# Attention and FFN on eight cores: v's third part moved between q's halves, and steps 12 and 13 put in another order

## The chip, the cores and the metric

The kernel runs on all 8 cores of one Trainium2 chip. Every core computes its own part of the output from its own inputs, and no core waits for another. The time is the device time of one execution in microseconds, that of the slowest core. Five engines of a core take part: TensorE (PE, the matmuls), VectorE (DVE), ScalarE (ACT), GpSimd (POOL) and SyncE (SP), which issues all DMA transfers. Each works through its instructions in the order in which they are written, and waits only at semaphores.

## The reference

One transformer layer: attention with rotary position embedding over 2 sequences of 1024 tokens with 512 features, 32 query heads in 8 groups that share keys and values, then a sum, a layer norm, a feed-forward part with a sparse mixture of low-rank experts, and another sum and layer norm. Cut to the attention, which is where the change lies:

```python
q = (hidden_states @ Wq.T).reshape(B, S, H, D).transpose(0, 2, 1, 3)
k, v = ...                     # the same with Wk and Wv, KV = 8 heads
q = q * cos + _rotate_half(q) * sin
k = k * cos + _rotate_half(k) * sin
scores = jnp.einsum('bhqd,bhkd->bhqk', q, k) / jnp.sqrt(D)
band = jnp.abs(i - j) < WINDOW            # 128: near tokens are masked out
scores = jnp.where(band[None, None], -jnp.inf, scores)
attn = jax.nn.softmax(scores, axis=-1)
out = jnp.einsum('bhqk,bhkd->bhqd', attn, v)
return out.transpose(0, 2, 1, 3).reshape(B, S, H * D) @ Wo.T
```

## The kernel before

Each core owns two tiles of 128 query tokens (`I = 2`) of one sequence and sees all 1024 keys of it, of which seven tiles of 128 (`TV = 7`) are not masked out as a whole. It goes through `G = 8` groups of 4 query heads. A step `s` (0 to 15) is one group with one query tile.

All products are made with split operands: a number is stored as a high part (a cast to fp32r) and a low part (the number less its high part, again fp32r), and a product takes three matmuls, high by high, high by low and low by high. So each weight, each q, k and v and each tile of probabilities needs a cast and a subtraction. The casts (`*_high`) are ScalarE's. The subtractions (`split`, `qk_low`, `moved_low`, `p_low`, `o_low`, `v_low`) are shared out between GpSimd and VectorE.

The opening (before step 0) projects the first k (`project(0)`, `project(1)`), the first q in two halves (`project(2)`, `project(3)`), the next k (`project(4)`, `project(5)`) and four parts of v (`project_v(0)` to `project_v(3)`). A projection `r` of q or k goes on through VectorE's `times_tables(r)` (a product with cos, two with sin), a rope sum `rotated(r)` (on VectorE or GpSimd), ScalarE's cast `qk_high(r)`, and `qk_low(r)`. The sin products of `r` wait until the sum of `r - 1` is done, since they write the same buffer. The scores of step 0, head 1 go into the PSUM bank of q's second half, and so wait for `times_tables(3)`.

Within a step, TensorE computes the scores of the next step (`scores(s + 1, h)`), the output product of the step before (`times_wo(s - 1)`), projections for later groups, and the product of the probabilities with v. The probabilities must be turned for that. In steps 1 to 12 (`MOVED_STEPS`) VectorE turns blocks of 32 and the DMA moves them; ScalarE then casts the seven moved tiles (`moved_high(s, 0)` to `moved_high(s, 6)`), and the low parts follow, tiles 1, 3 and 5 on VectorE and tiles 0, 2, 4 and 6 on GpSimd (`moved_low`). TensorE takes them with `high_times_v` (two matmuls) and `low_times_v` (one). Step 12 is the last moved step (`last` in the code of GpSimd and ScalarE, `not more` in VectorE's). From step 13 on (`light_step`) no group is left to project, and TensorE turns the tiles itself (`turn_p`), with a cast `p_high` on ScalarE, a subtraction `p_low` on VectorE and `times_v` for each.

The order of the work on every engine is written out by hand, for each kind of step. Weights are loaded by SP into two staging buffers in turn; a load waits for the split of the weight before the last in the list. `masks_by_key(14)` builds the mask of step 14 in the cos table once that part of the table is out of use; `step_splits[12]` holds the two halves of wo of group 6 and the last wk.

Of the kernel before, what the change touches and what calls it, by code (L numbers as in the profile page):

```python
# [37 lines left out]
def attention_ffn(nc, xT, x, wq, wk, wv, wo, b_base, b_router, cosT, sinT, edges, inv_ranks, out):  # L38
# [106 lines left out]
    with ctx:  # L145
# [317 lines left out]
        def _(pool):  # L463
# [84 lines left out]
            split(*split_order[3])  # L548

# [35 lines left out]
            def even_step(s):  # L585
                todo, last = list(step_splits[s]), s == MOVED_STEPS[-1]
                split(*todo.pop(0))
                qk_low(step_rope(s, 0))
                if last:
                    masks_by_key(s + 2)  # L590
                else:
                    split(*todo.pop(0))
                moved_low(s, POOL_LOWS[0])
                moved_low(s, POOL_LOWS[1])
                if not last:
                    rotated(step_rope(s, 1))
                    split(*todo.pop(0))
                moved_low(s, POOL_LOWS[2])
                if last:
                    rotated(step_rope(s, 1))  # L600
                moved_low(s, POOL_LOWS[3])
                qk_low(step_rope(s, 1))
                for w in todo:
                    split(*w)
# [54 lines left out]
        def _(pe):  # L659
# [266 lines left out]
            project(3)  # L926
            pe.wait_ge(rope_sin, 1)
            project_v(2)
            scores(0, 0)
# [98 lines left out]
            def light_step(s):  # L1028
# [23 lines left out]
                turn_p(s, 4)  # L1052
                times_v(s, 3)
                if more:
                    times_wo(s - 1)
# [38 lines left out]
        def _(act):  # L1094
# [170 lines left out]
            def even_step(s):  # L1265
# [16 lines left out]
                if not last:  # L1282
                    split_high(*todo.pop(0))
                norm(s + 1, 1)
                moved_high(s, 5)
                norm(s + 1, 2)
                moved_high(s, 6)
# [5 lines left out]
                for w in todo:  # L1293
                    split_high(*w)
# [33 lines left out]
            def light_step(s):  # L1328
# [5 lines left out]
                p_high(s, 1)  # L1334
                if more:
                    exp(s + 1, 0)
# [43 lines left out]
        def _(dve):  # L1380
# [210 lines left out]
            rotated(1)  # L1591
# [50 lines left out]
            def even_step(s):  # L1642
# [10 lines left out]
                times_tables(step_rope(s, 1))  # L1653
                add_y(s - 1)
                moved_low(s, VECTOR_LOWS[0])
# [8 lines left out]
                if more:  # L1664
                    times_tables(step_rope(s + 1, 0))
                o_low(s)
# [31 lines left out]
            def light_step(s):  # L1698
# [14 lines left out]
                if more:  # L1713
                    invert(s + 1, 1)
                    mask_max(s + 1, 2)
                else:
                    add_y(s - 1)
                    stats_1(0)
# [123 lines left out]
```

## Time and profile before

| | us |
|---|---|
| median of 3 runs | 398.35 (397.9 to 407.84) |
| profiled execution, device time | 399.46 |
| its span, slowest core | 397.6 |
| busy in the span: PE, DVE, POOL, ACT | 381.3, 316.5, 278.7, 263.6 |
| DMA, mean rate | 126 GB/s |

The span runs from the first to the last instruction of the slowest core. A row of a timeline gives the start, the duration, the engine, the line of the code, the operation, what it writes and reads, the shapes and how many instructions of a kind follow one another; in brackets stands how long the engine had been idle before, and which instruction ended the wait. Matmuls are pipelined, so the durations of matmuls overlap; the distance of two starts tells the pace. "L515" is line 515 of the code.

### The profile page before, as it was taken

The numbers are of one execution on the slowest core, as the hardware profiler recorded it, in microseconds if no ns is written. First come the engines' busy times: TensorE is split into PE (matmuls) and PEld (weight loads), VectorE is DVE, ScalarE is ACT, GpSimd is POOL, SyncE is SP. The second block draws the span as 40 slices with busy tenths as digits, with TensorE's granted clock in tenths as the row PEclk, the third lists the DMA queues.
The fourth block names the chain that finished last, engine by engine and source line by source line (L and its number), as shares of the span: only waits on it lengthen the run. The fifth ranks groups of instructions, "written<-read, shape, count | busy, mean of one in ns | idle before, by whom it ended". The sixth has DMA issues, their size and how long they took to land.

```text
span 397.6 us, 6128 instructions; the slowest of 8 cores (392.6 to 397.6 us)
## 1 busy us (share of the span) xinstructions
PE 381.3 (96%) x2111; PEld 326.3 (82%) x2111; DVE 316.5 (80%) x570; ACT 263.6 (66%) x424; POOL 278.7 (70%) x241
## 2 busy tenths in 40 slices
PE   8979999998999999999999999999899989999995
PEld 3878898886888988898988888888789877887895
DVE  2589897869797989899897979798779966776644
ACT  3443757656878859595959686776859596676321
POOL 2081747777797969877898878786888889477700
PEclk9989999999999999999999999999999998999998
DMA  7951121672737283746456472636365730430001
GB/s 162 311 188 53 61 71 59 183 188 69 187 112 186 102 195 111 187 127 144 147 156 163 134 208 87 160 98 154 123 175 163 178 88 0 134 107 0 2 0 54
DMA packets 19167, 49.96 MB, mean 126 GB/s; under 512 B 4416, under 2 KB 4928, under 8 KB 19136
## 3 DMA queue, kind: packets, MB, share of 16 engines
q1 hardware_dynamic: 19136, 49.57, 44.9%
q8 instruction: 17, 0.28, 0.3%
q14 instruction: 14, 0.11, 0.1%
HBM read 27.01 MB, written 0.52 MB: 69 GB/s over the span
## 4 chain that ended last, share of the span: by engine, by line
PE 41%; DVE 19%; ACT 10%; POOL 8%; SPq 7%; issue 7%; DMA 6%; ACTq 0%; DVEq 0%
SPq L419 7%; DVE p L1478 4%; ACT p L1122 4%; PE ps_s L662 3%; DVE p_lo L1482 3%; PE ps_s L664 3%; PE ps_s L663 3%; DMA stage<-in_wq 3%; POOL p_lo L515 3%; DVE p L1460 3%; PE ps_r L662 2%; PE ps_r L664 2%; PE ps_r L663 2%; ACT pM_hi L1145 2%; DMA p<-p 2%
## 5 line engine op out<-in xcount | busy, mean ns | idle before, releaser
L1122 ACT ACTIVATE p<-p,neg_max 128x896 f32<-128x896 f32 x64 | 66.6, 1041 | 26.9 <-DVE neg_max L1463 26.5
L515 POOL TENSOR_TENSOR p_lo<-p,pM_hi 128x512 fp32r<-128x512 f32 x48 | 65.6, 1385 | 13.8 <-ACT pM_hi L1145 13.8
L1478 DVE STREAM_TRANSPOSE p<-p 128x896 f32<-128x896 f32 x48 | 51.7, 1093 | 4.0 <-ACT p L1128 3.9
L1128 ACT ACTIVATE p<-p,row_inv 128x896 f32<-128x896 f32 x52 | 52.5, 1036 | 1.1 <-DVE row_inv L1468 1.1
L1460 DVE CUSTOM_DVE_ANT_0 p<-ps_s,mask 128x896 f32<-128x896 f32 x48 | 51.9, 1081 | 1.0 <-PE ps_s L664 0.8
L1145 ACT CAST pM_hi<-p 128x512 fp32r<-128x512 f32 x84 | 47.4, 612 | 6.1 <-DMA p<-p 6.1
L662 PE MATMUL ps_s<-k_hi,q_hi 128*128 128x448 f32 (+2 forms) x128 | 47.9, 375 | 0.2
L663 PE MATMUL ps_s<-k_lo,q_hi 128*128 128x448 f32 (+2 forms) x128 | 47.3, 369 | 0.0
L664 PE MATMUL ps_s<-k_hi,q_lo 128*128 128x448 f32 (+2 forms) x128 | 47.2, 369 | 0.0
L1482 DVE TENSOR_TENSOR p_lo<-p,pM_hi 128x512 fp32r<-128x512 f32 x36 | 45.7, 1271 | 1.5 <-ACT pM_hi L1145 1.5
L491 POOL TENSOR_TENSOR rope_a<-rope_a,rope_s 128x512 f32<-128x512 f32 x27 | 37.5, 1390 | 13.0 <-DVE rope_s L1414 13.0
L476 POOL TENSOR_TENSOR wq_lo<-stage,wq_hi 128x512 fp32r<-128x512 f32 x18 | 23.3, 1297 | 27.3 <-ACT wq_hi L1176 27.1
L809 PE MATMUL ps_o<-p_lo,v_hi 128*128 128x512 f32 x84 | 31.5, 417 | 4.7 <-POOL p_lo L515 3.4
L803 PE MATMUL ps_o<-pM_hi,v_hi 128*128 128x512 f32 x84 | 34.3, 409 | 0.8 <-ACT pM_hi L1145 0.7
L804 PE MATMUL ps_o<-pM_hi,v_lo 128*128 128x512 f32 x84 | 34.1, 406 | 0.0
L662 PE MATMUL ps_r<-x_hi,wq_hi 128*128 128x256 f32 x112 | 32.0, 285 | 0.6 <-DVE rope_s L1414 0.6
L664 PE MATMUL ps_r<-x_hi,wq_lo 128*128 128x256 f32 x112 | 31.7, 283 | 0.0
L663 PE MATMUL ps_r<-x_lo,wq_hi 128*128 128x256 f32 x112 | 31.6, 283 | 0.0
L1149 ACT CAST oT_hi<-ps_o 128x512 fp32r<-128x512 f32 x15 | 8.8, 585 | 33.4 <-PE ps_o L809 32.1
L1468 DVE RECIPROCAL row_inv<-row_sum 128x1 f32<-128x1 f32 x64 | 9.8, 156 | 24.1 <-ACT p L1122 23.9
L504 POOL TENSOR_TENSOR q_lo<-rope_a,q_hi 128x512 fp32r<-128x512 f32 x14 | 19.8, 1417 | 11.7 <-ACT q_hi L1108 11.7
L662 PEld LDWEIGHTS ps_s<-k_hi,q_hi 128*128 128x128 f32 x128 | 24.1, 188 | 4.3 <-DVE q_lo L1437 0.6
(300 smaller groups left out, 1154.8 us busy)
## 6 DMA issues: line engine op xcount, KB each, us to landing
p<-p SPq DMA_DIRECT2D x192, 112.0 KB, 2.3
stage<-in_wq SPq DMA_DIRECT2D x18, 512.0 KB, 3.4
stage<-in_wo SPq DMA_DIRECT2D x16, 512.0 KB, 3.8
stage<-in_wk SPq DMA_DIRECT2D x8, 256.0 KB, 2.9
stage<-in_wv SPq DMA_DIRECT2D x4, 512.0 KB, 3.4
p<-in_xT SPq DMA_DIRECT2D x4, 256.0 KB, 5.6
p<-in_xT SPq DMA_DIRECT2D x2, 512.0 KB, 9.0
stage<-in_wv SPq DMA_DIRECT2D x2, 256.0 KB, 7.5
```

The costliest lines, as they stand in the source:

```text
L491: nc.gpsimd.tensor_tensor(rope_a[:, r % 2, :], rope_a[:, r % 2, :], rope_s[:], ALU.add)\
L515: nc.gpsimd.tensor_tensor(raw_tile(s, t, p_lo), raw_tile(s, t), high_tile(t).bitcast(F32), ALU.subtract).then_inc(pM_split, 1)
L662: nc.tensor.matmul(out_, a_hi, b_hi, start=first, stop=False)
L663: nc.tensor.matmul(out_, a_hi, b_lo, start=False, stop=False)
L664: return nc.tensor.matmul(out_, a_lo, b_hi, start=False, stop=last)
L803: nc.tensor.matmul(out_bank(s), v_hi[v], hi, start=t == 0, stop=False)
L1122: nc.scalar.activation(row(s, h), row(s, h), ACT.Exp, bias=neg_max[:, s % 2, h:h + 1], scale=SCALE, accum_out=row_sum[:, s % 2, h:h + 1]). ...
L1128: nc.scalar.activation(row(s, h), row(s, h), ACT.Copy, scale=row_inv[:, s % 2, h:h + 1]).then_inc(normed_last, 1)
L1145: nc.scalar.copy(high_tile(t), raw_tile(s, t)).then_inc(pM_hi_done, 1)
L1460: nc.vector.tensor_tensor_reduce(row(s, h), *tiles, 1.0, MASKED, ALU.add, ALU.max, row_max[:, j, h:h + 1]).then_inc(masked, 1)
L1478: nc.vector.transpose(row(s, h), row(s, h)).then_inc(blocks_turned, 1)
L1482: nc.vector.tensor_tensor(raw_tile(s, t, p_lo), raw_tile(s, t), high_tile(t).bitcast(F32), ALU.subtract).then_inc(pM_split_last, 1)
```

## The change

In the opening, `project_v(2)` goes ahead of `project(3)`, so v's third part lies between q's halves on TensorE, and `rotated(1)` goes from VectorE to GpSimd, behind the split of q's second half. In step 12, GpSimd builds the mask of step 14 and does q's low part ahead of the split of wo, and its four low parts of the moved tiles in a row, with the rope sum behind them. ScalarE casts moved tiles 5 and 6 ahead of two norms, and leaves the casts of wo's second half and of the last wk to step 13, behind the casts of its first two tiles. VectorE does its first low part ahead of the rope products, and its sum into y behind the last low part. In step 13, TensorE's `times_wo(12)` goes ahead of `times_v(13, 3)`. In steps 13 and 14 a maximum on VectorE goes ahead of a reciprocal.

```diff
             rotated(0)
             split(*split_order[3])
+            rotated(1)
...
             def even_step(s):                     # GpSimd
                 todo, last = list(step_splits[s]), s == MOVED_STEPS[-1]
-                split(*todo.pop(0))
-                qk_low(step_rope(s, 0))
                 if last:
                     masks_by_key(s + 2)
-                else:
+                    qk_low(step_rope(s, 0))
+                    split(*todo.pop(0))
+                else:
+                    split(*todo.pop(0))
+                    qk_low(step_rope(s, 0))
                     split(*todo.pop(0))
...
                 moved_low(s, POOL_LOWS[2])
+                moved_low(s, POOL_LOWS[3])
                 if last:
                     rotated(step_rope(s, 1))
-                moved_low(s, POOL_LOWS[3])
...
             project(2)
-            project(3)
             pe.wait_ge(rope_sin, 1)
             project_v(2)
+            project(3)
...
                 turn_p(s, 4)                      # TensorE, light_step
+                if more and has_moved(s - 1):
+                    times_wo(s - 1)
                 times_v(s, 3)
-                if more:
+                if more and not has_moved(s - 1):
                     times_wo(s - 1)
...
                 moved_high(s, 4)                  # ScalarE, even_step
-                if not last:
+                if last:
+                    moved_high(s, 5)
+                    moved_high(s, 6)
+                    norm(s + 1, 1)
+                    norm(s + 1, 2)
+                else:
                     split_high(*todo.pop(0))
-                norm(s + 1, 1)
-                moved_high(s, 5)
-                norm(s + 1, 2)
-                moved_high(s, 6)
+                    norm(s + 1, 1)
+                    moved_high(s, 5)
+                    norm(s + 1, 2)
+                    moved_high(s, 6)
...
                 o_high(s)
-                for w in todo:
-                    split_high(*w)
...
                 p_high(s, 1)                      # ScalarE, light_step
+                if has_moved(s - 1):
+                    for w in step_splits[s - 1][1:]:
+                        split_high(*w)
...
             qk_low(0)                             # VectorE, opening
-            rotated(1)
             rope(2)
...
                 invert(s + 1, 2)                  # VectorE, even_step
-                times_tables(step_rope(s, 1))
-                add_y(s - 1)
-                moved_low(s, VECTOR_LOWS[0])
+                if more:
+                    times_tables(step_rope(s, 1))
+                    add_y(s - 1)
+                    moved_low(s, VECTOR_LOWS[0])
+                else:
+                    moved_low(s, VECTOR_LOWS[0])
+                    times_tables(step_rope(s, 1))
...
                 moved_low(s, VECTOR_LOWS[2])
                 if more:
                     times_tables(step_rope(s + 1, 0))
+                else:
+                    add_y(s - 1)
...
                 if more:                          # VectorE, light_step
+                    mask_max(s + 1, 2)
                     invert(s + 1, 1)
-                    mask_max(s + 1, 2)
```

## Rows read from the trace of the kernel before

**Rows 1.** The page's part 1: busy us, share of the span, instructions.
```profile
PE 381.3 (96%) x2111; PEld 326.3 (82%) x2111; DVE 316.5 (80%) x570; ACT 263.6 (66%) x424; POOL 278.7 (70%) x241
```
**Rows 2.** Comparison of the cores: span and mean granted clock of TensorE.
```profile
core 1: 397.6 us, clock 0.989
...
core 4: 396.5 us, clock 1.000
```
**Rows 3.** Timeline of TensorE on core 1, step 12 into 13.
```profile
326.04 0.50 PE L809 MATMUL ps_o<-p_lo,v_hi 128*128 128x512 f32 x1 [1.75 <-POOL p_lo L515]
...
332.70 0.60 PE L767 MATMUL ps_t<-ident,p 128*128 128x128 f32 x4
```
**Rows 4.** Timeline of TensorE on core 4, the same stretch.
```profile
324.96 0.50 PE L809 MATMUL ps_o<-p_lo,v_hi 128*128 128x512 f32 x1 [1.75 <-POOL p_lo L515]
...
331.60 0.60 PE L767 MATMUL ps_t<-ident,p 128*128 128x128 f32 x4
```
**Rows 5.** Timeline of TensorE on core 1, the opening.
```profile
23.46 0.58 PE L662 MATMUL ps_s<-x_hi,wq_hi 128*128 128x256 f32 x1 [2.23 <-POOL wq_lo L477]
...
30.82 0.28 PE L662 MATMUL ps_m<-wv_hi,x_hi 128*128 128x256 f32 x1
...
33.70 0.40 PE L662 MATMUL ps_s<-k_hi,q_hi 128*128 128x512 f32 x1
...
35.13 0.50 PE L662 MATMUL ps_s<-k_hi,q_hi 128*128 128x512 f32 x1
```
**Rows 6.** Timeline of TensorE on core 4, the opening.
```profile
25.25 0.39 PE L662 MATMUL ps_s<-x_hi,wq_hi 128*128 128x256 f32 x1 [1.10 <-POOL wq_lo L477]
...
34.24 0.50 PE L662 MATMUL ps_s<-k_hi,q_hi 128*128 128x512 f32 x1 [0.53 <-DVE rope_s L1414]
```
**Rows 7.** Timeline of GpSimd on core 1, step 12.
```profile
319.86 1.29 POOL L476 TENSOR_TENSOR wo_lo<-stage,wo_hi 128x512 fp32r<-128x512 f32 x1 [3.50 <-ACT wo_hi L1176]
...
322.36 1.30 POOL L504 TENSOR_TENSOR q_lo<-rope_a,q_hi 128x512 fp32r<-128x512 f32 x1
323.59 0.64 POOL L567 MEMSET cos_sb<- 128x640 bf16 x1
...
324.71 4.21 POOL L515 TENSOR_TENSOR p_lo<-p,pM_hi 128x512 fp32r<-128x512 f32 x3
328.88 1.73 POOL L491 TENSOR_TENSOR rope_a<-rope_a,rope_s 128x512 f32<-128x512 f32 x1
```
**Rows 8.** Timeline of ScalarE on core 1, step 12 into 13.
```profile
322.48 1.66 ACT L1145 CAST pM_hi<-p 128x512 fp32r<-128x512 f32 x3 [0.28 <-DMA p<-p]
...
329.02 1.04 ACT L1128 ACTIVATE p<-p,row_inv 128x896 f32<-128x896 f32 x1
...
333.38 1.05 ACT L1176 CAST wo_hi<-stage 128x1024 fp32r<-128x1024 f32 x1
```
**Rows 9.** Timeline of VectorE on core 1, step 11 (first row) and step 12.
```profile
306.71 0.64 DVE L1482 TENSOR_TENSOR p_lo<-p,pM_hi 128x512 fp32r<-128x512 f32 x1
...
323.86 0.69 DVE L1409 TENSOR_TENSOR rope_a<-ps_r,cos_sb 128x512 f32<-128x512 f32 x1 [1.45 <-PE ps_r L664]
...
326.61 1.17 DVE L1482 TENSOR_TENSOR p_lo<-p,pM_hi 128x512 fp32r<-128x512 f32 x1
...
327.78 3.38 DVE L1482 TENSOR_TENSOR p_lo<-p,pM_hi 128x512 fp32r<-128x512 f32 x2
```
**Rows 10.** Timeline of TensorE on core 1, step 13, output product of step 12.
```profile
344.88 1.07 PE L831 MATMUL ps_m<-wo_hi,oT_lo 128*128 128x512 f32 x4
```
**Rows 11.** Timeline of VectorE on core 1, the opening.
```profile
27.59 0.77 DVE L1423 TENSOR_TENSOR rope_a<-rope_a,rope_s 128x512 f32<-128x512 f32 x1
...
32.97 0.68 DVE L1409 TENSOR_TENSOR rope_a<-ps_s,cos_sb 128x512 f32<-128x512 f32 x1
```
**Rows 12.** Timeline of GpSimd on core 1, the opening.
```profile
27.07 0.75 POOL L553 TENSOR_SCALAR p<-p 128x128 bf16<-128x128 f32 x1
```
**Rows 13.** Windows on core 1, step 12: stretch, length, busy us, granted clock, DMA.
```profile
327.00:331.00 4.00, 4.00 (x13) 3.07 (x12) 4.00 (x4) 3.42 (x6) 4.00 (x4) 0.57 0.00 0
```

## The prediction

> **What bounds the kernel now.** I read the page's part 1 first, then the comparison of the cores, then the timeline of TensorE for its gaps, and last the timelines of the engines that TensorE waited for in those gaps. Part 1 says that TensorE is busy for 96% of the span [rows 1]. The reader is to see that there is little to win anywhere: 397.6 - 381.3 = 16.3 us of this core's span are not matmul time. An edit that doesn't remove matmuls can only shorten waits of TensorE. The comparison of the cores shows how much of the time is luck of one core: core 1 sets the span with 397.6 us, core 4 follows with 396.5 [rows 2], and the other six are faster.
>
> The diff touches two of the gaps. One is step 12. There the matmul of the first low part (low_times_v(12, 0)) starts at 326.04 after 1.75 us without work, released by GpSimd's subtraction, and the step's last matmul is followed by the turn of step 13 at 332.70 [rows 3]. Core 4 shows the same stretch: 1.75 us of idle, and 331.60 - 324.96 = 6.64 us from that matmul to the turn, against 332.70 - 326.04 = 6.66 on core 1 [rows 3, 4]. The other is the opening, where core 1 stood 2.23 us before q's first half and core 4 stood 1.10 us before q's second half [rows 5, 6].
>
> **Step 12: what moves, and what it is worth.** On GpSimd the low parts of step 12 stand behind a split of wo, the low part of q (322.36, 1.30 us), and the new mask by key (323.59 to 324.71, 1.12 us) [rows 7]. After the change q's low part and the mask are issued ahead of the split. The cast that q's low part needs was done long before: it ran at 322.36 without a wait, directly behind the split. The mask needs only k's last rope product, which VectorE finished in step 11. GpSimd stands idle for 3.50 us ahead of that split, waiting for its cast [rows 7], so both fit there at no cost, and if that cover were gone they would cost their 2.4 us again. The split then ends at 322.36 as now and GpSimd is free for low parts.
>
> ScalarE's first cast of a moved tile starts at 322.48, when the DMA of p has landed, and three of them take 1.66 us, so the first ends near 323.06, the third at 324.14 [rows 8]. That becomes the limit for tile 0: GpSimd works from 323.06 to about 324.4. Now it ends at 324.71 + 4.21 / 3 = 326.1. TensorE would reach that matmul at 326.04 - 1.75 = 324.29, so almost all of the first wait goes.
>
> What is late next? Low parts 1, 3 and 5 are VectorE's. Now rope's products (323.86, three instructions of 0.7) and a sum into y stand ahead of part 1, which runs at 326.61 for 1.17 us, parts 3 and 5 at 327.78 for 3.38 [rows 9]. After the change part 1 goes first. Tile 1 is cast by 323.6, and the subtraction takes 1.2 beside GpSimd's: until about 324.9. The rope products take 2.1, until 327.0, part 3 then 1.2 to 1.7, until 328.2 to 328.7, part 5 the same again, until 329.6 to 330.1. The sum into y is put behind them. On ScalarE the casts of tiles 5 and 6 move ahead of two norms: tile 6 is now cast just ahead of the last norm, until about 329.1 [rows 8], and without two norms of 1.04 us before it until about 327.1. GpSimd does parts 0, 2, 4 and 6 in a row, at 4.21 / 3 = 1.4 each, from 323.06 until 328.7, or 329.2 with a wait for a cast between, and the rope sum, which now stands ahead of part 6 (328.88, 1.73 us [rows 7]), follows. So VectorE's part 5 ends last, at 329.6 to 330.1. Two low matmuls at 0.24 us each follow (part 5 and part 6). The turn of step 13 comes at 330.1 to 330.6. It also waits for the last norm of ScalarE, which ends at 330.06 today [rows 8] and should end there again, since ScalarE does the same work in another order. Take 330.5: 332.70 - 330.5 = **2.2 us** won. The bounds: if all of VectorE's three parts take 1.7 us, the turn comes at about 331.4, gain 1.3. If nothing interferes, the norm holds it at 330.2, gain 2.5.
>
> The interference is the uncertain size. The row shows the same VectorE subtraction at 0.64 us in one place and at 3.38 / 2 = 1.69 in another, where GpSimd's takes 1.73 instead of 1.30 [rows 7, 9]. The Trainium skill (SBUF — State Buffer, Who interferes with whom) states that a VectorE instruction with two SBUF inputs and a GpSimd instruction that reads SBUF exclude each other, the later one blocking fully. That speaks against putting low parts of both engines in a row. If the seven parts never overlap, they end at 323.06 + 4 x 1.30 + 3 x 0.64 = 330.2 and the turn follows one matmul later, a gain of 2.3 us; if they don't disturb each other, the norm binds and the gain is 2.5. Both lie inside the bounds above, and the trace with its 1.69 and 1.73 is nearer to the first.
>
> **Step 13.** The casts of wo's second half (333.38, 1.05 us) and of the next wk go from ahead of ScalarE's first high part to behind its second [rows 8]. They delay the exponentials of step 14 instead. That is at most 2 x 1.05 = 2.1 us and at least nothing. I take nothing: the output matmuls of step 12 (twelve of about 0.23 us; their last four start at 344.88 [rows 10]) are put ahead of the fourth value product, and these 2.7 us cover its cast and subtraction. GpSimd's split of wo starts when the cast is done, needs twice 1.3 us, and must now be ready 0.7 us sooner, by the three matmuls of that value product. The two exchanged VectorE instructions (a maximum ahead of a reciprocal) cost no work. No DMA is moved in SP's queue; the loads that wait for these splits come about 1 us later and have their data used a step later.
>
> **The opening.** Two effects of opposite sign. VectorE loses one rope sum, 0.77 us at 27.59 [rows 11]; GpSimd gets it. GpSimd's split of q's second half ended at 27.07, where its mask building began [rows 12], so the sum runs there for about 1.3 us, until 28.35, just when VectorE's ended (28.36). The next rope's sin products wait for it, so VectorE gains up to 0.75 us, and GpSimd's masks start 1.3 us later with several us to spare. Scores (0, 1) now wait for VectorE's products of q's second half: on core 4 they start at 34.24 after 0.53 of idle [rows 6]. Where that chain is the limit the change is worth **-0.75 us**, and v's third part fills the 1.10 us before q's second half.
>
> On core 1 it is different. There q's halves follow each other, and v's third part takes 30.82 to 33.70, 24 matmuls at 0.12 us [rows 5]. After the change q's second half ends where v's part ends now: 33.70 - 0.12 + 0.28 = 33.86. The products of that half took from 32.97 to the release of scores (0, 1) at 35.13, 2.16 us [rows 5, 11]. So these scores start at 33.86 + 2.16 = 36.02, **0.9 us** later. More than that it can't be, since nothing else stands ahead of those products. So the opening is worth -0.75 to +0.9 us, by the core.
>
> **Sum.** The profiled execution took 399.46 us with a span of 397.6: 1.86 us lie around the span. Core 1: 397.6 - 2.2 + 0.9 = 396.3. Core 4: 396.5 - 2.2 - 0.75 = 393.55. The same execution would take 396.3 + 1.86 = 398.2, a gain of 1.3. The median of the runs, 398.35, is 1.1 below the profiled one. From it the change gives 397.05 where the slowest core is like core 1, and 395.4 where it is like core 4. Cores of the first kind win less, so they will be the slowest more often: I take **396.6**.
>
> **Rivals.**
> - *The opening wins on the slowest core too* and step 12 gives its full 2.5 us: 398.35 - 2.5 - 0.75 = 395.1. For it: core 4's gap. Against: core 1 is the slowest here.
> - *The wait goes over to VectorE's low parts* and step 12 gives only 1.3: with the +0.9 of the opening, 397.95. For it: the 1.69 us rows.
> - *The clock takes it.* Between 327 and 331 core 1 was granted 0.57 of full speed, so mostly the lower of the two levels (1.2 GHz), after it had stood for 1.75 us; core 4 was granted 1.000 throughout [rows 2, 13]. It cost nothing, since both take the same 6.65 us [rows 3, 4]. With the waits gone it would show: 4 us at 0.57 hold 1.7 us of work less than 4 us at 1.00, so 398.35 - 1.3 + 1.7 = 398.75. Against it: a shorter wait ahead of these matmuls.
> - *Slower than before:* the moved casts delay the exponentials of step 14, ScalarE's high parts queue behind these, and TensorE waits for the third one. At the price of both casts, 2.1 us, core 1's gain of 1.3 turns into a loss of 0.8: 399.15. It decides once TensorE waits more than 1.3 us in step 13. Against it: today all high parts of step 13 stand behind the same casts, and the step runs without a large gap.
> - *No effect:* the moved tiles land too late for any order to matter: 398.35. Against it: GpSimd starts part 0 some 1.65 us after its cast is done.
>
> **How the numbers follow.** Forecast 0.58 (its own range 395.8 to 397.4), opening wins 0.14, VectorE's low parts 0.14, clock 0.05, slower 0.06, no effect 0.03. The range 394.7 to 398.7 holds all but parts of the outermost cases, and the spread of the runs (397.9 to 399.5) is of the same size. Faster or slower by over 2% (8 us, about what a measurement of this kernel can tell from no change) would need more than all gaps that the diff touches: 0.01 and 0.02; within 2%: 0.97.
>
> **What would show it.** In the new profile the first low matmul of step 12 should wait less than 0.5 us, the longest wait there should be for VectorE's part 3 or 5, and the time from the first high matmul of step 12 to the turn of step 13 should be 2.2 us shorter on every core. Step 13 should show no new gap above 0.5 us. In the opening, scores (0, 1) should wait for rope's products on a core like core 1 by about 1 us. I am wrong if step 12 is no shorter, if the casts of step 13 open a gap, or if the opening loses on all cores.

## The result, and the profile after

The changed kernel takes 395.89 us (395.49 to 396.61, four runs) against 398.31 for the kernel before, measured beside it. The ratio is 0.9949 with a 95% interval of 0.9931 to 0.9967, so it is 1.3 to 2.7 us faster, well inside 2%. The profiled execution took 396.61 us with a span of 394.8, so 1.81 us lie around the span, as 1.86 did before.

The page of the changed kernel, part 1 [rows 1]: busy time, share of the span, instructions.

```profile
span 394.8 us, 6127 instructions; the slowest of 8 cores (390.3 to 394.8 us)
PE 379.2 (96%) x2111; PEld 325.0 (82%) x2111; DVE 312.5 (79%) x569; ACT 263.1 (67%) x424; POOL 280.2 (71%) x242
```

TensorE still sets the time; 394.8 - 379.2 = 15.6 us of this core's span are without matmul, where it was 16.3 on another core. The comparison of the cores [rows 2] gives core 2 as the slowest; most rows below are from it:

```profile
core 2: 394.8 us, clock 0.993
```

**Step 12.** The timeline of TensorE on core 2, from the first low matmul of step 12 to the turn of step 13 [rows 3, 4]:

```profile
324.62 0.51 PE L812 MATMUL ps_o<-p_lo,v_hi 128*128 128x512 f32 x1 [0.37 <-POOL p_lo L515]
...
328.28 0.73 PE L812 MATMUL ps_o<-p_lo,v_hi 128*128 128x512 f32 x2 [0.28 <-DVE p_lo L1493]
...
329.97 0.74 PE L812 MATMUL ps_o<-p_lo,v_hi 128*128 128x512 f32 x2 [0.49 <-DVE p_lo L1493]
330.55 0.60 PE L770 MATMUL ps_t<-ident,p 128*128 128x128 f32 x4
```

The first wait is 0.37 us instead of 1.75 (0.11 to 0.56 on the eight cores, 1.49 to 1.79 before). The later ones, 0.28 and 0.49, are for VectorE's parts 3 and 5, as the prediction had it. The reason stands on the other three engines. GpSimd on core 2 [rows 7]:

```profile
321.09 1.30 POOL L477 TENSOR_TENSOR wo_lo<-stage,wo_hi 128x512 fp32r<-128x512 f32 x1
323.28 6.09 POOL L515 TENSOR_TENSOR p_lo<-p,pM_hi 128x512 fp32r<-128x512 f32 x4 [0.89 <-ACT pM_hi L1150]
329.33 1.72 POOL L491 TENSOR_TENSOR rope_a<-rope_a,rope_s 128x512 f32<-128x512 f32 x1
```

VectorE on core 2 [rows 9]:

```profile
323.75 1.36 DVE L1493 TENSOR_TENSOR p_lo<-p,pM_hi 128x512 fp32r<-128x512 f32 x1 [1.40 <-ACT pM_hi L1150]
...
327.25 2.67 DVE L1493 TENSOR_TENSOR p_lo<-p,pM_hi 128x512 fp32r<-128x512 f32 x2
329.84 0.68 DVE L1504 TENSOR_TENSOR y<-ps_m,y 128x512 f32<-128x512 f32 x1
```

GpSimd now waits 0.89 us for the first cast, where it had the mask and q's low part still ahead of it. Its four parts run in a row, 6.09 / 4 = 1.52 us each. VectorE's take 1.36, 1.33 and 1.33 us, and part 5 ends at 327.25 + 2.67 = 329.92, just ahead of TensorE's last pair.

ScalarE on core 2, steps 12 and 13 [rows 8]:

```profile
322.58 1.66 ACT L1150 CAST pM_hi<-p 128x512 fp32r<-128x512 f32 x3 [0.42 <-DMA p<-p]
...
325.19 2.17 ACT L1150 CAST pM_hi<-p 128x512 fp32r<-128x512 f32 x4
327.26 2.90 ACT L1133 ACTIVATE p<-p,row_inv 128x896 f32<-128x896 f32 x3
331.09 0.62 ACT L1113 CAST q_hi<-rope_a 128x512 fp32r<-128x512 f32 x1 [0.92 <-POOL rope_a L491]
...
332.09 0.59 ACT L1139 CAST pM_hi<-ps_t 128x512 fp32r<-128x512 f32 x1
334.08 0.59 ACT L1139 CAST pM_hi<-ps_r 128x512 fp32r<-128x512 f32 x1 [1.40 <-PE ps_r L770]
334.57 1.05 ACT L1181 CAST wo_hi<-stage 128x1024 fp32r<-128x1024 f32 x1
335.51 0.62 ACT L1181 CAST wk_hi<-stage 128x512 fp32r<-128x512 f32 x1
```

The last norm ends at 327.26 + 2.90 = 330.16, and the turn follows VectorE, not the norm. The two weight casts stand behind the second high part of step 13.

**The opening.** TensorE on core 2 [rows 5, 6], then VectorE [rows 11], then GpSimd [rows 12]:

```profile
31.70 0.50 PE L665 MATMUL ps_s<-k_hi,q_hi 128*128 128x512 f32 x1 [2.16 <-DVE q_lo L1448]
...
33.72 0.56 PE L665 MATMUL ps_s<-k_hi,q_hi 128*128 128x512 f32 x1 [0.54 <-DVE rope_s L1425]
```

```profile
26.02 0.69 DVE L1420 TENSOR_TENSOR rope_a<-ps_s,cos_sb 128x512 f32<-128x512 f32 x1
27.11 0.69 DVE L1424 TENSOR_TENSOR rope_s<-ps_s,sin_sb 64x512 f32<-64x512 f32 x1 [0.40 <-POOL rope_a L491]
...
28.60 1.31 DVE L1434 TENSOR_TENSOR rope_a<-rope_a,rope_s 128x512 f32<-128x512 f32 x1
29.83 1.22 DVE L1444 TENSOR_TENSOR k_lo<-rope_a,k_hi 128x512 fp32r<-128x512 f32 x1
```

```profile
25.27 1.80 POOL L491 TENSOR_TENSOR rope_a<-rope_a,rope_s 128x512 f32<-128x512 f32 x1 [0.70 <-DVE rope_s L1425]
...
28.63 0.73 POOL L476 TENSOR_TENSOR wk_lo<-stage,wk_hi 128x256 fp32r<-128x256 f32 x1
29.32 1.17 POOL L477 TENSOR_TENSOR wk_lo<-stage,wk_hi 128x256 fp32r<-128x256 f32 x1
```

TensorE waits 2.16 us ahead of scores(0,0) (0.90 to 2.16 on the eight cores) for q's low part, which stands at the end of VectorE's chain. The rope sum took 1.80 us on GpSimd, and VectorE stood 0.40 us for it. What follows on GpSimd moved back with it, and its split of the next wk now lies beside VectorE's second rope sum and k's low part: these take 1.31 and 1.22 us. On core 1 before they took 1.12 and 0.68, and only the second half of the split lay beside the sum (VectorE, VectorE, GpSimd):

```profile
30.48 1.12 DVE L1423 TENSOR_TENSOR rope_a<-rope_a,rope_s 128x512 f32<-128x512 f32 x1
31.52 0.68 DVE L1433 TENSOR_TENSOR k_lo<-rope_a,k_hi 128x512 fp32r<-128x512 f32 x1
...
30.31 0.74 POOL L477 TENSOR_TENSOR wk_lo<-stage,wk_hi 128x256 fp32r<-128x256 f32 x1
```

The windows of core 2 (length, busy time of each engine with instructions, granted clock, DMA share, GB/s) [rows 13]:

```profile
34.00:38.00 4.00, 4.00 (x12) 3.32 (x12) 3.93 (x10) 2.19 (x4) 0.00 (x0) 0.57 0.00 0
38.00:50.00 12.00, 11.81 (x68) 10.48 (x67) 9.30 (x20) 8.24 (x13) 7.09 (x6) 1.00 0.27 68
```

Behind the wait the granted clock is 0.57 between 34 and 38, so mostly the lower level of 1.2 GHz.

**Where the time went.** I cut the timelines of all eight cores at five marks. "Chain" runs from the cos product of rope 1 to scores(0,1); "to first turn" from there to the first turn of step 0; "step 12" from its last projection matmul to the turn of step 13; "steps 13 to 15" from there to the turn of y. Each number is a mean over the eight cores of one profiled execution, in us. "Fallen" counts the cores on which the second stretch takes over 13.5 us: these take 13.54 to 14.09, the others 12.93 to 13.24, nearly all of them 12.95. The granted clock is below 1.00 on all that are counted, and on two more cores (core 6 of the changed kernel, core 2 of GpSimd's step 12 back), where it fell already with scores(0,0) and cost this stretch 0.1 and 0.3 us.

| kernel | chain | to first turn | fallen | step 12 | steps 13 to 15 |
|---|---|---|---|---|---|
| before | 10.73 | 12.94 | 0 | 9.14 | 42.01 |
| changed | 11.16 | 13.37 | 3 | 7.17 | 41.38 |
| old opening | 10.63 | 12.95 | 0 | 7.24 | 41.39 |
| new opening alone | 10.96 | 13.16 | 2 | 9.19 | 41.83 |
| rope sum on VectorE | 10.66 | 13.09 | 1 | 7.37 | 41.39 |
| v's third part back | 10.83 | 13.10 | 1 | 7.36 | 41.38 |
| weight casts back | 11.13 | 13.29 | 3 | 7.30 | 42.69 |
| times_wo back | 10.95 | 13.31 | 3 | 7.36 | 41.56 |
| GpSimd's step 12 alone | 10.83 | 12.95 | 0 | 7.92 | 43.17 |
| GpSimd's step 12 back | 11.07 | 13.08 | 1 | 9.00 | 41.39 |

The stretch between the first turn and step 12 is 274.2 to 275.2 us in all of them, the tail, up to the last matmul, 18.25 to 18.31, and the chain starts at 22.3 to 23.5 us. No edit lies ahead of the chain or in steps 0 to 11, so in each of these two stretches single executions differ by about 1 us for reasons that the table doesn't show. In the changed kernel step 12 gives 1.97 us, steps 13 to 15 give 0.63, and the opening takes back 0.43 + 0.43.

### The profile page after: what moved, and what is told of

Read it like the earlier page. It is cut to its first block, busy times and chain, and to the rows that moved or that the text cites. A ratio compares the mean times of both kernels' runs of the same rounds, so it can differ in the third digit from the quotient of the medians.

```text
span 394.8 us, 6127 instructions; the slowest of 8 cores (390.3 to 394.8 us)
## 1 busy us (share of the span) xinstructions
PE 379.2 (96%) x2111; PEld 325.0 (82%) x2111; DVE 312.5 (79%) x569; ACT 263.1 (67%) x424; POOL 280.2 (71%) x242
## 4 chain that ended last, share of the span: by engine, by line
PE 44%; DVE 15%; SPq 13%; ACT 7%; DMA 7%; POOL 7%; issue 6%; ACTq 0%; DVEq 0%; POOLq 0%
SPq L419 12%; DVE p L1489 4%; PE ps_s L665 4%; PE ps_s L666 4%; PE ps_s L667 4%; DMA p<-p 3%; DVE p_lo L1493 3%; PE ps_r L665 3%; PE ps_r L667 3%; PE ps_r L666 3%; DMA sin_sb<-in_sinT 3%; ACT pM_hi L1150 2%; ACT p L1127 2%; PE ps_t L770 2%; PE ps_o L812 2%
## 5 line engine op out<-in xcount | busy, mean ns | idle before, releaser
L515 POOL TENSOR_TENSOR p_lo<-p,pM_hi 128x512 fp32r<-128x512 f32 x48 | 66.6, 1408 | 16.2 <-ACT pM_hi L1150 16.1
L491 POOL TENSOR_TENSOR rope_a<-rope_a,rope_s 128x512 f32<-128x512 f32 x28 | 39.0, 1394 | 12.8 <-DVE rope_s L1425 12.8
L1493 DVE TENSOR_TENSOR p_lo<-p,pM_hi 128x512 fp32r<-128x512 f32 x36 | 42.3, 1176 | 3.3 <-ACT pM_hi L1150 3.3
```

The costliest lines, as they stand in the source:

```text
L515: nc.gpsimd.tensor_tensor(raw_tile(s, t, p_lo), raw_tile(s, t), high_tile(t).bitcast(F32), ALU.subtract).then_inc(pM_split, 1)
L1493: nc.vector.tensor_tensor(raw_tile(s, t, p_lo), raw_tile(s, t), high_tile(t).bitcast(F32), ALU.subtract).then_inc(pM_split_last, 1)
```

## The experiments

**The opening undone.** Steps 12 and 13 stay new; `project(3)`, `project_v(2)` and `rotated(1)` go back to their old places.

```diff
             split(*split_order[3])            # GpSimd
-            rotated(1)
...
             project(2)                        # TensorE
+            project(3)
             pe.wait_ge(rope_sin, 1)
             project_v(2)
-            project(3)
...
             qk_low(0)                         # VectorE
+            rotated(1)
```

> The changed kernel with the opening of the kernel before; steps 12 and 13 stay changed. Theory A, the opening lost time (VectorE's chain 0.4 us longer, and the clock fell behind the wait ahead of the first scores on some cores, 1.1 us there): about 1 us faster than the changed kernel, 394.9 us; scores (0, 1) start 10.7 us after rope 1's cos product on the mean of the cores (11.2 in the changed kernel) and the first turn 12.9 us after these scores on every core. Theory B, the opening won about 0.7 us as where VectorE's chain is the limit: 396.6. Theory C, the opening did nothing: 395.9.

396.78 us (six runs), ratio 0.9941 with 0.9926 to 0.9956 against 398.93 before on its chip: 1.8 to 3.0 us. By the table, step 12 gives 1.90 us here and steps 13 to 15 give 0.62, 2.5 together. The whole gain is here; the new opening adds none that can be measured. The rows come out as theory A had them (chain 10.63, no core fallen), but its time doesn't: 394.9 would be a ratio of 0.9914 to the kernel before, outside the interval, while theory C, no effect, lies within it. So what the new opening costs beside the new steps 12 and 13 isn't shown in the time.

**The new opening alone,** on the kernel before.

```diff
             split(*split_order[3])            # GpSimd
+            rotated(1)
...
             project(2)                        # TensorE
-            project(3)
             pe.wait_ge(rope_sin, 1)
             project_v(2)
+            project(3)
...
             qk_low(0)                         # VectorE
-            rotated(1)
```

> The kernel before with the new opening alone. Theory A: 0.4 to 1.5 us slower than before, about 399.3; theory B: 0.7 us faster, 397.6; theory C: 398.3. Steps 12 to 15 as in the kernel before: 9.1 us from the last projection of step 12 to the turn of step 13, 42.0 from there to the first turn of y.

400.38 us (ten runs), ratio 1.0037 with 1.0019 to 1.0055: 0.8 to 2.2 us slower, as theory A had it. The chain is 0.23 us longer than in the kernel before, and two cores fell; on the mean of the cores that is 0.45 us of the loss, and the rest of it isn't placed. Over the five profiled executions with the whole new opening (rows changed, new opening alone, weight casts back, times_wo back and GpSimd's step 12 back of the table) 12 of 40 cores fell; over the three with the old one 0 of 24 (core 1 of the kernel before had fallen earlier, between 24 and 27 us). The slowest of eight cores counts, so one fallen core can cost the kernel its 1.1 us.

**Its two halves.** First the rope sum goes back to VectorE and v's third part stays between q's halves:

```diff
             split(*split_order[3])            # GpSimd
-            rotated(1)
...
             qk_low(0)                         # VectorE
+            rotated(1)
```

> The changed kernel with rope 1's sum on VectorE again; v's third part stays between q's halves. If the rope sum on GpSimd is what lengthens VectorE's chain: the chain of 11.2 us falls to 10.7 or less, and the wait ahead of the first scores by the same. If the place of v's third part does it: 11.2 stays. In both cases the wait stands in one piece ahead of the first scores, so the clock may still fall on some cores.

Then v's third part goes back behind q's second half and the rope sum stays with GpSimd:

```diff
             project(2)
+            project(3)
             pe.wait_ge(rope_sin, 1)
             project_v(2)
-            project(3)
```

> The changed kernel with v's third part behind q's second half again; rope 1's sum stays on GpSimd. If the sum on GpSimd lengthens VectorE's chain: 11.2 us stays; if the place of v's third part does it: 10.7. The wait of TensorE is split between q's second half and the first scores, so if the clock falls only behind one long wait, the first turn comes 12.9 us after scores (0, 1) on all cores.

397.87 us (nine runs), ratio 0.9958 (0.9941 to 0.9974), and 396.55 us (four runs), ratio 0.9934 (0.9918 to 0.9950): the times part them neither from each other nor from the changed kernel. The chain says more: with the sum on VectorE it is 10.66 us, as in the old opening; with the sum on GpSimd 10.83. Part of that is chance, since the low part of the first k stands in the chain and takes 0.69 to 1.61 us, by how far it meets GpSimd's split of wq. On the cores where it took 0.69 the chain is 10.29 to 10.31 us with the old opening and 10.62 to 10.73 with the new one, 10.63 to 10.65 with the sum alone on GpSimd, and 10.30 with v's third part alone in its new place (core 1; core 0 waits besides, as shown below). So the sum on GpSimd costs the chain 0.35 us. One core fell in each of the two runs, in the second one behind a wait of only 1.11 us. The forecast price of v's third part, +0.9 us since q's second half comes later, shows on two cores of the first run, at half that size or less. TensorE on core 0 of it:

```profile
33.97 0.50 PE L664 MATMUL ps_s<-k_hi,q_hi 128*128 128x512 f32 x1 [0.97 <-DVE rope_s L1424]
```

These scores(0,1) wait 0.97 us (0.76 on core 2, 0.51 to 0.54 on the six others), so they lose about 0.45 at most.

**The two weight casts back** at the end of ScalarE's step 12, the rest as changed.

```diff
                 o_high(s)                     # ScalarE, even_step
+                for w in todo:
+                    split_high(*w)
...
                 p_high(s, 1)                  # ScalarE, light_step
-                if has_moved(s - 1):
-                    for w in step_splits[s - 1][1:]:
-                        split_high(*w)
```

> The changed kernel with ScalarE's casts of wo's second half and of the last wk at the end of step 12 again, ahead of step 13's first high part. Theory: these casts held up the first high and low parts of step 13, and with them the maxima behind them on VectorE; the time between the third and the fourth turn of step 13 goes back from 2.36 to 2.82 us, step 12 stays at 7.2 us, steps 13 to 15 take 0.46 us more. Rival: the maximum ahead of the reciprocal, or the moved output product, shortened step 13; then 2.36 stays.

One run gave 398.58 us beside 399.62 before. Here and in the three experiments that follow the table is read and not the time, since the 22 runs of the kernel before beside the experiments above lay between 398.06 and 400.26 us. Steps 13 to 15 take 42.69 us instead of 41.38: 1.31 us lost, where the theory had 0.46. It was right about the place but not about the size: the third to the fourth turn takes 2.99 us, and the second to the third, which it had left out, 1.82 instead of 1.14. The rival fell, since 2.36 didn't stay. ScalarE on core 2, with the turn of step 13 at 329.40:

```profile
329.94 0.62 ACT L1113 CAST q_hi<-rope_a 128x512 fp32r<-128x512 f32 x1 [0.92 <-POOL rope_a L491]
330.47 0.58 ACT L1154 CAST oT_hi<-ps_o 128x512 fp32r<-128x512 f32 x1
330.94 1.06 ACT L1181 CAST wo_hi<-stage 128x1024 fp32r<-128x1024 f32 x1
331.89 0.62 ACT L1181 CAST wk_hi<-stage 128x512 fp32r<-128x512 f32 x1
332.41 0.59 ACT L1139 CAST pM_hi<-ps_t 128x512 fp32r<-128x512 f32 x1
```

The first high part comes 332.41 - 329.40 = 3.01 us behind the turn. In the changed kernel it is 332.09 - 330.55 = 1.54, in the kernel before 334.85 - 332.70 = 2.15 (core 1). It is later than before because GpSimd's rope sum is now behind the last low part: q's cast, which had stood 2.06 us ahead of the turn, follows it by half a microsecond, and the weight casts queue behind it. So the casts had to move for two thirds of step 12's gain to last.

**The output product back** behind the fourth value product.

```diff
-                if more and has_moved(s - 1):
-                    times_wo(s - 1)
                 times_v(s, 3)
-                if more and not has_moved(s - 1):
+                if more:
                     times_wo(s - 1)
```

> The changed kernel with the output product of step 12 behind the fourth value product of step 13 again. If it covers the later casts as the prediction says: the fourth value product waits for its low part, 0.1 to 2 us more between the fifth and the sixth turn of step 13 (3.88 us now). If the casts are no burden where they stand now: nothing changes beyond 0.1 us.

One run, 398.05 us beside 399.62. The fifth to the sixth turn of step 13 takes 4.02 to 4.06 us instead of 3.87 to 3.89, and steps 13 to 15 take 41.56, 0.18 more: a small part of the gain.

**GpSimd's order of step 12 alone,** on the kernel before.

```diff
-                split(*todo.pop(0))           # GpSimd, even_step
-                qk_low(step_rope(s, 0))
                 if last:
                     masks_by_key(s + 2)
-                else:
+                    qk_low(step_rope(s, 0))
+                    split(*todo.pop(0))
+                else:
+                    split(*todo.pop(0))
+                    qk_low(step_rope(s, 0))
                     split(*todo.pop(0))
...
                 moved_low(s, POOL_LOWS[2])
+                moved_low(s, POOL_LOWS[3])
                 if last:
                     rotated(step_rope(s, 1))
-                moved_low(s, POOL_LOWS[3])
```

> The kernel before with GpSimd's new order of step 12 alone (mask and q's low part ahead of the split, four low parts in a row). Theory: the first low matmul waits about 0.5 us in place of 1.75, but VectorE's low parts still stand behind the rope products and the sum into y, and end as late as before; step 12 from the last projection to the turn takes about 8.1 us (9.1 before, 7.2 changed). Rival, GpSimd's order is all that counts: 7.2. Rival, it is hidden behind VectorE altogether: 9.1.

One run, 400.13 us beside 399.62. TensorE on core 2, the waits of step 12 and the first of step 13:

```profile
325.03 0.50 PE L811 MATMUL ps_o<-p_lo,v_hi 128*128 128x512 f32 x1 [0.55 <-POOL p_lo L515]
...
327.48 0.50 PE L811 MATMUL ps_o<-p_lo,v_hi 128*128 128x512 f32 x1 [0.46 <-DVE p_lo L1484]
...
331.07 0.50 PE L811 MATMUL ps_o<-p_lo,v_hi 128*128 128x512 f32 x1 [0.39 <-POOL p_lo L515]
...
335.48 0.47 PE L793 MATMUL ps_o<-pM_hi,v_hi 128*128 128x512 f32 x1 [0.58 <-ACT pM_hi L1136]
```

Step 12 wins 1.22 us (7.92, the theory had 8.1) and steps 13 to 15 lose 1.16 again, through the same queue on ScalarE: the second to the third turn of step 13 takes 2.12 us instead of 1.14, 0.58 of it waiting for the first high part. Nothing is left of the gain.

**GpSimd's order of step 12 undone,** the rest as changed: the same edit the other way round.

> The changed kernel with GpSimd's order of step 12 as in the kernel before. Theory: the last low part of GpSimd stands behind the rope sum again and sets the end; 8.7 to 9.1 us for step 12. Rival, VectorE's and ScalarE's order is what counts: 7.2 to 7.5.

One run, 398.02 us beside 399.62. Step 12 is back at 9.00 us, as the theory had it. TensorE on core 2:

```profile
324.88 0.50 PE L810 MATMUL ps_o<-p_lo,v_hi 128*128 128x512 f32 x1 [1.84 <-POOL p_lo L515]
...
330.75 0.51 PE L810 MATMUL ps_o<-p_lo,v_hi 128*128 128x512 f32 x1 [1.36 <-POOL p_lo L515]
```

Part 0 is waited for as before (1.84 us), and part 6 stands behind the rope sum. Steps 13 to 15 keep their 0.62 us. So in step 12 the order on GpSimd is worth 1.2 us by itself, that on VectorE and ScalarE 0.1, and both together 2.0. VectorE's order and ScalarE's weren't tried apart.

**The last four runs** took place on a chip that granted only 0.84 to 0.91 of TensorE's clock in every execution, of the kernel before too (419.9 us), so their times are compared only with one another, and mainly VectorE's and GpSimd's rows are read. The changed kernel once more:

> The changed kernel once more, on the chip of the next three runs. Every theory expects what the first run of it gave: about 2.4 us under the kernel before, step 12 about 7.2 us from its last projection matmul to the turn of step 13, the chain from rope 1's cos product to scores(0,1) 11.0 to 11.3 us (mean over the cores), and about 3 of 8 cores on which the stretch from scores(0,1) to the first turn takes 14 instead of 12.95 us. If the clock's part is chance of an execution, the number of such cores may be anything from 1 to 5.

417.99 us (417.67 to 418.88), 1.9 us under the kernel before. TensorE reaches scores(0,0) later there and waits 0 to 0.41 us for q's low part; no core fell.

Then GpSimd's split of the next wk held back until q's low part is done:

```diff
+            pool.wait_ge(qk_split, 3)
             split(*split_order[4])
```

> The changed kernel, with GpSimd's split of the next wk held back until q's first low part is done, so that it runs beside VectorE's products from PSUM and no longer beside the second rope sum and k's low part. Theory of contention: these two VectorE instructions fall from 1.31 and 1.22 us to 0.7 to 0.8 each, the chain from 11.16 to about 10.2 us, TensorE's wait ahead of scores(0,0) gets 1 us shorter, and fewer cores lose clock: 1.0 to 1.4 us faster than the changed kernel. Rival (the rope sum on GpSimd is the loss, whatever runs beside it): both instructions may get shorter, but the chain stays at 11.0 to 11.2 us. Third: TensorE then waits for the late weight ahead of project(4), and what is won goes there.

418.47 us (417.07 to 419.62). VectorE on core 2 of this run:

```profile
27.50 0.69 DVE L1435 TENSOR_TENSOR rope_a<-rope_a,rope_s 128x512 f32<-128x512 f32 x1
28.11 0.68 DVE L1445 TENSOR_TENSOR k_lo<-rope_a,k_hi 128x512 fp32r<-128x512 f32 x1
28.95 0.69 DVE L1449 TENSOR_TENSOR q_lo<-rope_a,q_hi 128x512 fp32r<-128x512 f32 x1 [0.16 <-ACT q_hi L1114]
30.83 0.69 DVE L1421 TENSOR_TENSOR rope_a<-ps_s,cos_sb 128x512 f32<-128x512 f32 x1 [1.19 <-PE ps_s L668]
```

The same core of the run ahead of it, without the edit:

```profile
27.55 1.29 DVE L1434 TENSOR_TENSOR rope_a<-rope_a,rope_s 128x512 f32<-128x512 f32 x1
28.77 1.22 DVE L1444 TENSOR_TENSOR k_lo<-rope_a,k_hi 128x512 fp32r<-128x512 f32 x1
29.92 0.68 DVE L1448 TENSOR_TENSOR q_lo<-rope_a,q_hi 128x512 fp32r<-128x512 f32 x1
```

Contention is shown: 1.29 + 1.22 us become 0.69 + 0.68, and so on every core, when nothing else is changed than the start of GpSimd's split. The low clock of TensorE doesn't make the longer times: the first run of the changed kernel has 1.28 to 1.31 and 1.21 to 1.22 on its eight cores. On core 0, where VectorE waits no longer for TensorE, the chain is 9.73 us, 0.9 shorter than the 10.64 of core 2 in the changed kernel. What that is worth in time at full clock is not shown: on the seven other cores VectorE waits 0.22 to 1.62 us (1.19 above) for q's second half, which TensorE projects late at its granted 0.81, and the time is the same.

Four matmuls in the wait ahead of scores(0,0):

```diff
             project(3)
+            for _ in range(4):
+                nc.tensor.matmul(ps_t[:], x_hi[:, 0, 0:P], x_hi[:, 0, 0:BANK], start=True, stop=True)
             scores(0, 0)
```

> The changed kernel with four more matmuls (128x512, into a bank that is free at that time, 4 x 0.24 = 0.94 us, their result is not used) between the projection of q's second half and scores(0,0), in the wait of 0.9 to 2.2 us there. Theory of the clock (TensorE loses clock behind a long wait ahead of these scores): the wait is 0.94 us shorter, no core or one falls, and the stretch from scores(0,1) to the first turn is 12.95 us on nearly all cores, where 3 of 8 took 14; the time is the same to 0.5 us shorter. Rival (that stretch is longer for another reason, such as late weights or low parts): 3 of 8 cores still take 14 us. Where the wait is under 0.94 us on a core, the four matmuls themselves cost the rest, up to 0.1 us.

417.6 us (416.39 to 419.82). No core fell, but none did without the edit either, so this run tells nothing about the clock.

Last a version from the parts that won: the old opening, the split held back, and the first scores of step 14 ahead of the last two low matmuls of step 12. Of its edit only this last part is printed.

```diff
                 high_times_v(s, 6)            # TensorE, even_step
+                if s == MOVED_STEPS[-1]:
+                    scores(s + 2, 0)
                 low_times_v(s, 5)
...
                 if has_moved(s - 1):          # light_step
-                    scores(s + 1, 0)
                     scores(s + 1, 1)
```

> The old opening, with the wk split held back as in f2, the new steps 12 and 13, and the first scores of step 14 put between the last high and the last two low matmuls of step 12 (they stood behind the turn of step 13). Theory: scores(14,0), 1.3 us, fill the last wait of step 12 (0.49 us) and the end of the norm (330.2 against a turn at 330.55), so the first turn of step 13 comes 0.8 us later and the second 0.5 to 0.8 us earlier than without; the opening's chain is 0.3 to 0.5 us shorter than the 10.63 of the old opening, since its second rope sum of 1.11 us no longer meets GpSimd. Together 0.8 to 1.3 us faster than the run that undid the opening alone, so about 394.8 to 395.5 us against a kernel before of 398.4. Rival: the value products of step 13 then wait for their casts and low parts, which have 1.5 us instead of 2.9 between the turns, and steps 12 and 13 together gain nothing; then 395.6 to 396.2.

416.66 us (nine runs, 414.86 to 423.13) against 417.99: the lowest median of the four, with a wide spread. Whether at full clock it is the forecast 0.8 to 1.3 us faster than the run with the opening undone stays open.

## Why the prediction was right, point by point

**The sum.** 396.6 was forecast, 395.89 measured, inside the range and just inside the likeliest case's own (395.8 to 397.4). It was right because its largest term was; two smaller terms were wrong, in opposite directions, and that they nearly cancel is luck. On the mean of the cores the table accounts for 1.97 + 0.63 - 0.86 = 1.74 us, where the medians lie 2.42 apart. The slowest core makes the rest: in the two profiled executions the mean of the eight spans fell by 1.5 us (394.3 to 392.8), that of the slowest core by 2.8, and which core is the slowest changes from one execution to the next.

**Step 12: right.** A first wait under 0.5 us was forecast: it is on four cores (0.11 to 0.44), and 0.55 or 0.56 on the other four. The longest wait was to be for VectorE's part 3 or 5: so on the first four (0.48 to 0.49), while on the others the first wait is still the longest. Core 2 can be held against the forecast for core 1, since ScalarE's first cast of step 12 starts at 322.58 there and at 322.48 in the kernel before: the last norm ends 7.58 us behind it in both (330.16 and 330.06), and the turn starts 330.55 - 322.58 = 7.97 us behind it, where 330.5 - 322.48 = 8.02 was forecast. 2.2 us were to be won on every core: the mean is 1.97, inside the bounds of 1.3 and 2.5. VectorE's parts took 1.33 to 1.36 us, GpSimd's 1.52 against 1.4 assumed. One step of the working is off by a little: with parts 3 and 5 at 1.2 to 1.7 us each, part 5 ends at 329.4 to 330.4, not 329.6 to 330.1; it ended at 329.92.

**Step 13, "I take nothing": wrong by about half a microsecond.** The third and the fourth turn of step 13, on core 1 before and on core 2 after, and ScalarE's first high part before:

```profile
336.74 0.60 PE L767 MATMUL ps_t<-ident,p 128*128 128x128 f32 x4
...
339.55 0.60 PE L767 MATMUL ps_r<-ident,p 128*128 128x128 f32 x4
```

```profile
334.58 0.60 PE L770 MATMUL ps_t<-ident,p 128*128 128x128 f32 x4
...
336.97 0.60 PE L770 MATMUL ps_r<-ident,p 128*128 128x128 f32 x4
```

```profile
334.85 0.59 ACT L1134 CAST pM_hi<-ps_t 128x512 fp32r<-128x512 f32 x1
```

From the third turn to the fourth it took 339.55 - 336.74 = 2.81 us before and 336.97 - 334.58 = 2.39 after (2.81 to 2.83 and 2.36 to 2.39 over the cores): with the high part 1.54 instead of 2.15 us behind the turn, two small waits of TensorE are gone. The other 0.2 us of steps 13 to 15 lie ahead of y's turn in step 15. They are gone in the new opening alone too, where these steps are unchanged, but not with GpSimd's order alone; what made them was not found.

The moved casts were also priced from the wrong side. The prediction asked what they delay in their new place: the exponentials, which did come later, 336.04 - 330.55 = 5.49 us behind the turn instead of 337.40 - 332.70 = 4.70, without a new wait. It didn't ask what they would cost in the old place once GpSimd's rope sum, and with it q's cast, came later: 1.31 us, two thirds of what step 12 gave.

**The opening: the step that failed.** In it, "the sum runs there for about 1.3 us" was mis-sized; it took 1.74 to 1.80. And "VectorE gains up to 0.75 us" had the wrong sign; on cores that are otherwise alike it loses 0.35: GpSimd's list moved back with the sum, and its split of wk came to lie beside VectorE's sum and k's low part. The chain is 0.43 us longer in this execution, and 0.32 in the mean of the five with the new opening (11.05) over the three with the old (10.73).

The other term, +0.9 us on a core like core 1, didn't occur: in the changed kernel no scores(0,1) wait longer than 0.54 us. What made core 1 of the kernel before special is a window of its trace:

```profile
24.00:27.00 3.00, 3.00 (x17) 3.00 (x16) 2.78 (x4) 0.62 (x1) 3.00 (x3) 0.52 0.36 97
```

Behind its wait of 2.23 us [rows 5] it had been granted 0.52, and so projected q late. The mechanism as such was met at half the size with the sum back on VectorE (0.97 us ahead of scores(0,1) on core 0), and where the clock was lower: 1.19 us of VectorE waiting for q's second half in the run with the split held back. That the opening takes back 0.86 us on the mean, about the +0.9 that the sum has for a core like core 1, is chance, since contention and the clock make it.

**The rivals.** *The opening wins* fell: alone it loses 0.8 to 2.2 us. *VectorE's low parts* fell: step 12 gave 1.97 us and not 1.3, though these parts are the wait that is left. *The clock* was named for the wrong place: in step 12 the granted clock is 1.00 on all eight cores between 323 and 331, but behind the wait in the opening it falls on four, which cost three of them 1.1 us and which no step priced. In step 12 the edit takes falls away: with GpSimd's old order (before, new opening alone, GpSimd's step 12 back; first wait 0.98 to 1.95 us) 8 of 24 cores fell there, with the new order, in seven runs, 0 of 56. Before, that cost the step nothing: from the first low matmul to the turn it took 6.64 to 6.66 us on all eight cores, fallen (0 and 1) or not. *Slower through the casts* and *no effect* fell.

## What to carry to other kernels

When work goes over to another engine, price it in the company that it gets there, and then go down that engine's list: everything behind it moves too and meets new neighbours. When a wait is taken away, look for what it had covered on other engines; here two casts of 1.7 us together had to move with it, or two thirds of the gain would have been given back a step later. A wait of TensorE can cost more than its length: where the clock fell behind one in the opening, it cost the core up to 1.1 us more, and the slowest of eight cores counts.

## What the runs showed of the hardware that was not expected

Sums and subtractions of two SBUF operands on VectorE and GpSimd come close to excluding each other. On core 2 the two engines did a rope sum, k's low part and a split of two halves between 28.60 and 30.97 us, 2.37 us. At their undisturbed pace (0.61 us from start to start on VectorE in the run with the split held back, 0.70 for a half of wk on GpSimd) they need 2 x 0.61 + 2 x 0.70 = 2.62 one after the other. The Trainium skill (SBUF — State Buffer, Who interferes with whom) has the later one blocked fully; the trace agrees to a tenth. Which of two is the later one can't be read here: the sum starts 0.03 us ahead of the split and takes 1.31 us, while the split's first half keeps its 0.73.

The fall of the clock isn't ordered by the length of the wait alone. In the changed kernel the four cores that fell had waited 1.79, 1.15, 2.16 and 1.79 us ahead of scores(0,0); one that waited 1.45 kept 1.00. What decides it was not found.
